# First K product ahead of the other projections, batch 0 normalised tile by tile, second residual sum in smaller pieces, one bias product in a post-LN decoder layer

**Profile.** How to read it: one execution, slowest core, us unless ns; L and a number is a source line. 1 busy time by engine, 2 the same in 40 slices (tenths; PEclk the granted TensorE clock), 3 DMA queues, 4 the chain that set the end, 5 groups by cost and what they waited for, 6 DMA issues and landing times. The chain is left out here.

```text
span 117.9 us, 2264 instructions
## 1 busy us (share of the span) xinstructions
PE 104.7 (89%) x856; PEld 71.9 (61%) x856; DVE 86.3 (73%) x211; ACT 70.5 (60%) x105; POOL 28.1 (24%) x42
## 2 busy tenths in 40 slices
PE   4969999989899999999989998969999979999930
PEld 4933567474665665566654554323779968999820
DVE  0545996887299999797798809999956885647572
ACT  4013568967998899848989739879441342244200
POOL 7303833850592200520020002130001120200021
PEclk9999999999999999999999999999999999999996
DMA  2999999989346683050019200000000000020002
GB/s 72 306 283 372 372 409 387 304 234 207 66 72 133 133 169 62 0 89 6 0 33 200 39 0 0 0 6 0 0 3 0 6 0 0 0 89 0 6 0 89
DMA packets 7882, 12.22 MB, mean 104 GB/s; under 512 B 832, under 2 KB 5184, under 8 KB 7872
## 3 DMA queue, kind: packets, MB, share of 16 engines
q1 hardware_dynamic: 6304, 8.26, 21.0%
q0 software_dynamic: 1280, 3.80, 17.1%
q10 hardware_dynamic: 288, 0.02, 0.2%
HBM read 7.75 MB, written 0.52 MB: 70 GB/s over the span
## 5 line engine op out<-in xcount | busy, mean ns | idle before, releaser
L497 ACT ACTIVATE weights<-ps,mask_bias 128x1024 f32<-128x1024 f32 x32 | 33.9, 1111 | 6.2 <-PE ps L1049 5.6
L756 DVE TENSOR_SCALAR weights<-weights 128x1024 f32<-128x1024 f32 x32 | 22.5, 712 | 7.8 <-ACT weights L497 7.7
L1062 PE MATMUL ps<-weights,v_sb 128*32 128x256 f32 x256 | 18.0, 387 | 1.5 <-DVE weights L756 1.5
L1062 PEld LDWEIGHTS ps<-weights,v_sb 128*32 128x32 f32 x256 | 6.2, 109 | 11.3 <-issue 5.0
L315 POOL TENSOR_TENSOR rstd<-var_eps,power 128x2 f32<-128x2 f32 x7 | 5.8, 822 | 20.6 <-DVE var_eps L565 20.5
L534 ACT ACTIVATE silu<-ps,col 128x256 f32<-128x256 f32 (+1 forms) x12 | 5.0, 466 | 7.6 <-PE ps L931 7.6
L1049 PE MATMUL ps<-q_high,k_high 32*128 32x512 f32 x64 | 8.1, 492 | 1.5 <-ACT weights L497 1.2
L467 ACT ACTIVATE hidden_high<-silu 128x512 fp32r<-128x512 f32 x6 | 3.8, 631 | 8.0 <-DVE silu L828 5.8
L968 PE MATMUL ps<-w_in_sb,z_t 128*128 128x512 f32 x16 | 7.4, 597 | 0.7 <-DVE z_t L576 0.7
L1049 PEld LDWEIGHTS ps<-q_high,k_high 32*128 32x128 f32 x64 | 3.2, 182 | 7.6 <-issue 7.4
L369 POOL TENSOR_TENSOR rstd<-var_eps,power 128x2 f32<-128x2 f32 x2 | 1.7, 859 | 24.2 <-DVE var_eps L565 24.2
(11 more groups left out here) (148 smaller groups left out, 258.9 us busy)
## 6 DMA issues: line engine op xcount, KB each, us to landing
ctx_sb<-ctx_t SPq DMA_DIRECT2D x2, 512.0 KB, 7.5
gate_sb<-gate_t SPq DMA_DIRECT2D x1, 768.0 KB, 10.0
down_sb<-down_t SPq DMA_DIRECT2D x1, 768.0 KB, 13.8
gate_low<-gate_sb POOLq DMA_DIRECT2D x1, 768.0 KB, 5.8
down_low<-down_sb POOLq DMA_DIRECT2D x1, 768.0 KB, 5.8
row<-rows SPq DMA_DIRECT2D x1, 640.0 KB, 8.6
up_sb<-up_t SPq DMA_DIRECT2D x1, 640.0 KB, 11.2
up_low<-up_sb POOLq DMA_DIRECT2D x1, 640.0 KB, 5.8
```

The costliest lines, as they stand in the source:

```text
L497: nc.scalar.activation(weights[:, (e - 1) % NE], ps[:, k0:k0 + 2, :].rearrange("p a (h s) -> p (a h) s", h=2), ACT.Exp, scale=SCORE_SCALE, ...
L756: nc.vector.tensor_scalar(w, w, E_HIGH, E_LOW, ALU.min, ALU.max).then_inc(clipped, 1)
L1062: last = nc.tensor.matmul(ps[32 * j:32 * (j + 1), bank("pv", b, c), S * half:S * (half + 1)], v_sb[:, b * KT + kt, (2 * c + half) * HG + j ...
```

**Timings so far.**

| what | value |
|---|---|
| time, median of 3 runs | 119.74 us (119.69 to 119.88) |
| time of the profiled execution | 119.68 us |
| its span in the trace | 117.9 us |
| mean granted TensorE clock | 0.992 of full speed |
| busy: TensorE, its weight load | 104.7 us (89%), 71.9 us (61%) |
| busy: VectorE, ScalarE, GpSimd | 86.3 us (73%), 70.5 us (60%), 28.1 us (24%) |
| TensorE busy in 0 to 8 us | 5.29 us |
| TensorE busy in 32 to 72 us | 38.55 of 40 us |
| TensorE busy in 72 to 82 us | 8.37 of 10 us |

**Reference program.**

```python
def attn(X):                     # linear attention by a cosine similarity
    QKV = (layernorm(X) * gamma + beta) @ W_in + b_in
    Q, K, V = split(QKV, 3)
    K, V = rotary(K, 128), rotary(V, 128)
    A = 0.5 * sum_over_tokens(K / norm(K) * V / norm(V)) + 0.5
    return (A[:, None, :] * Q) @ W_out + b_out + X
def xattn(h, ctx, mask):         # 16 heads of 16, 512 context tokens
    q, k, v = h @ Wq.T + bq, ctx @ Wk.T + bk, ctx @ Wv.T + bv
    s = clip(where(mask, clip(q @ k.T / 4, -50, 50), -10000), -50, 50)
    p = softmax(s); p = p / (p.sum() + 1e-8)
    d = min(max(residual_scale, 0), 0.3) * ((p @ v) @ Wo.T + bo)
    return (d - mean(d)) / sqrt(var(d) + 1e-5) * ln_gamma + ln_beta
def ffn(x):                      # inner size 704, ternary weights with scales
    g, u = (x @ gate_w.T) * gate_s, (x @ up_w.T) * up_s
    return (silu(g) * u) @ down_w.T * down_s
x = layernorm(x + attn(x))
x = layernorm(x + xattn(x, ctx, mask))
x = layernorm(x + ffn(x))
```

**Patch.**

- The first K product (`first_k(0)`) goes ahead of the K/V projection, in two halves, between the transposes of the two tiles. Its weights and context are loaded right behind the first x tile; the context of batch 0 comes in two halves, the second x tile over ScalarE's queue. Later loads are reordered, and the row of biases is split in two.
- Batch 0's moments, root, normalisation, transposes and scaling are done for each tile alone, in banks of their own.
- The warm-up is 11 matmuls on a zeroed tile that VectorE writes, not 20 transposes of the identity.
- The order of head jobs on TensorE changes: `first_k(1, [0])` ahead of the similarity, `kv_proj(1, 1)` ahead of `q_proj(0, 0)`, `first_v(2)` ahead of the first scores. ScalarE takes K ahead of the squares.
- VectorE's work on the second sum of batch 0 starts a step earlier and is cut in smaller pieces over steps 5 to 11 of batch 1; `turn_pv(1, 0)` moves from step 12 to 15; `x2t` of batch 0 gets bank 2.
- The output bias is added by one product with two rows (high and low part together) for each tile, where two products with one row stood. The products of the heads wait for each head pair alone.
- In the feed-forward part `hidden_low(0, 1)` goes ahead of `gated(0, 2)`.

```diff
--- before.py
+++ after.py
@@ -40,13 +40,13 @@
 V_TILES = {(0, 0): (0,), (0, 1): (1,), (0, 2): (2, 3), (1, 0): (0, 1), (1, 1): (2, 3)}
-WARM_UP = 20
+WARM_UP = 11
 
...
 
-C_GAMMA, C_BETA, C_BIN, C_BQ, C_BK, C_GS, C_US, C_RS, C_HALF = 0, 2, 4, 6, 8, 10, 16, 22, 23
-NCOL = 25
+C_GAMMA, C_BETA, C_BIN, C_BQ, C_BK, C_GS, C_US, C_RS, C_HALF, C_PART = 0, 2, 4, 6, 8, 10, 16, 22, 23, 25
+NCOL = 27
 
@@ -72,7 +72,7 @@
                 5: [(("q", 1, 0), 5), (("q", 1, 1), 4)], 6: [(("v", 1, 1), 6)]}.get(w, [])
-    return {1: [(("delta", 0), 7)], 6: [(("x2t", 0), 6)]}.get(w, [])
+    return {1: [(("delta", 0), 7)], 6: [(("x2t", 0), 2)]}.get(w, [])
 
@@ -88,10 +88,10 @@
     jobs = [
-        (("zt", 0, 0), [0]), (("zt", 0, 1), [7]), (("kv", 0, 0), [2]), (("kv", 0, 1), [3]), (("k", 0, 0), [1]),
-        (("aq", 0), [4]), (("a", 0), [7]), (("k", 0, 1), [3]), (("zt", 1, 0), [5]), (("zt", 1, 1), [6]), (("y", 0), [0]),
-        (("kv", 1, 0), [2]), (("v", 0, 0), [7]), (("x1t", 0), [6]), (("v", 0, 1), [4]), (("q", 0, 0), [5]),
-        (("kv", 1, 1), [7]),
+        (("zt_first", 0, 0), [0]), (("zt_first", 0, 1), [7]), (("k", 0, 0), [1]), (("zt_first", 1, 0), [5]),
+        (("zt_first", 1, 1), [6]), (("kv", 0, 0), [2]), (("kv", 0, 1), [3]), (("aq", 0), [4]), (("k", 0, 1), [3]),
+        (("a", 0), [7]), (("zt", 1, 0), [5]), (("zt", 1, 1), [6]), (("y", 0), [0]), (("kv", 1, 0), [2]), (("v", 0, 0), [7]), (("v", 0, 1), [4]), (("x1t", 0), [6]), (("kv", 1, 1), [7]),
+        (("q", 0, 0), [5]), (("v", 0, 2), [4]),
     ]
@@ -102,7 +102,7 @@
     jobs += scores_of(0)
-    jobs += [(("v", 0, 2), [4]), (("q", 0, 1), [5])]
+    jobs += [(("q", 0, 1), [5])]
     for u in range(B * UNITS):
...
@@ -187,19 +187,21 @@
         silu = sb("silu", [P, 2, 2, S])
+        warm = kv_prod[:, 0, 0, 0:P]
         delta = turned[:].rearrange("p t a r -> p t (a r)")
...
         loaded = {n: sem(f"loaded_{n}") for n in
-                  ("x0", "x1", "col", "row", "late_row", "cos", "sin", "mask", "ctx0", "ctx1", "wk", "wv",
+                  ("x0", "x0_next", "x1", "col", "row", "out_row", "late_row", "cos", "sin", "mask", "ctx0", "ctx0_next", "ctx1", "wk", "wv",
                    "w_kv", "w_q", "w_out", "wq", "wo", "gate", "up", "down", "lb")}
...
         mask_ready = sem("mask_ready")
+        warm_ready = sem("warm_ready")
         res_ready = sem("res_ready")
...
@@ -267,15 +270,17 @@
             x_v = x.rearrange("(t p) d -> p t d", p=P)
-            sp.dma_start(x_sb[:, batch(0, TT)], x_v[:, batch(0, TT)]).then_inc(loaded["x0"], 16)
+            sp.dma_start(x_sb[:, 0], x_v[:, 0]).then_inc(loaded["x0"], 16)
+            sp.dma_start(wk_sb[:], by_chunk(wk_t)).then_inc(loaded["wk"], 16)
+            sp.dma_start(ctx_sb[:, 0, batch(0, T)], by_chunk(ctx_t)[:, 0, batch(0, T)]).then_inc(loaded["ctx0"], 16)
+            sp.dma_start(ctx_sb[:, 1, batch(0, T)], by_chunk(ctx_t)[:, 1, batch(0, T)]).then_inc(loaded["ctx0_next"], 16)
             sp.dma_start(w_in_sb[:, :, D:], by_chunk(w_in)[:, :, D:]).then_inc(loaded["w_kv"], 16)
-            sp.dma_start(row[:, 0:R_BV], rows[:, 0:R_BV].to_broadcast([P, R_BV])).then_inc(loaded["row"], 16)
-            sp.dma_start(x_sb[:, batch(1, TT)], x_v[:, batch(1, TT)]).then_inc(loaded["x1"], 16)
+            sp.dma_start(row[:, 0:R_BOUT], rows[:, 0:R_BOUT].to_broadcast([P, R_BOUT])).then_inc(loaded["row"], 16)
+            sp.dma_start(w_in_sb[:, :, 0:D], by_chunk(w_in)[:, :, 0:D]).then_inc(loaded["w_q"], 16)
             sp.dma_start(cos[:], rope_cos.rearrange("(t p) d -> p t d", p=P)).then_inc(loaded["cos"], 16)
             sp.dma_start(sin[:], rope_sin.rearrange("(t p) d -> p t d", p=P)).then_inc(loaded["sin"], 16)
-            sp.dma_start(wk_sb[:], by_chunk(wk_t)).then_inc(loaded["wk"], 16)
-            sp.dma_start(ctx_sb[:, :, batch(0, T)], by_chunk(ctx_t)[:, :, batch(0, T)]).then_inc(loaded["ctx0"], 16)
-            sp.dma_start(w_in_sb[:, :, 0:D], by_chunk(w_in)[:, :, 0:D]).then_inc(loaded["w_q"], 16)
+            sp.dma_start(x_sb[:, batch(1, TT)], x_v[:, batch(1, TT)]).then_inc(loaded["x1"], 16)
+            sp.dma_start(row[:, R_BOUT:R_BV], rows[:, R_BOUT:R_BV].to_broadcast([P, D])).then_inc(loaded["out_row"], 16)
             sp.dma_start(w_out_sb[:], by_chunk(w_out)).then_inc(loaded["w_out"], 16)
@@ -306,7 +311,7 @@
             nc.gpsimd.memset(v_sb[:, :, :, HD:], 1.0 + PROB_EPS).then_inc(v_ones, 1)
-            nc.gpsimd.memset(one_row[:].bitcast(F32), 1.0).then_inc(one_row_ready, 1)
+            nc.gpsimd.memset(one_rows[:].bitcast(F32), 1.0).then_inc(ones_ready, 1)
             pool.wait_ge(const_ready, 1)
@@ -314,7 +319,11 @@
                                         ALU.pow).then_inc(rstd_ready, 1)
-            inverse_root(0)
+            for t in range(TT):
+                uses[0] += 1
+                pool.wait_ge(var_ready, uses[0])
+                nc.gpsimd.tensor_tensor(rstd[:, 0, t:t + 1], var_eps[:, 0, t:t + 1], power[:, 0:1],
+                                        ALU.pow).then_inc(rstd_ready, 1)
             def cross_terms(b, t):
@@ -383,6 +392,7 @@
             act.dma_start(col[:], cols).then_inc(loaded["col"], 16)
+            act.dma_start(x_sb[:, 1], x.rearrange("(t p) d -> p t d", p=P)[:, 1]).then_inc(loaded["x0_next"], 16)
             act.dma_start(mask_sb[:], mask_cols).then_inc(loaded["mask"], 16)
@@ -404,6 +414,11 @@
 
+            def first_z_scale(t):
+                act.wait_ge(*filled("zt_first", t, 0))
+                nc.scalar.activation(z_t[:, 0, P * t:P * (t + 1)], ps[:, bank("zt_first", t, 0), 0:P],
+                                     ACT.Identity, scale=col[:, C_GAMMA:C_GAMMA + 1],
+                                     bias=col[:, C_BETA:C_BETA + 1]).then_inc(*take("zt_first", t, 0))
             def z_scale(b):
...
@@ -468,10 +483,11 @@
             act.wait_ge(loaded["col"], 16)
-            z_scale(0)
+            first_z_scale(0)
+            first_z_scale(1)
+            take_k(0, 0)
             square_norms(0, 0)
             square_norms(0, 1)
-            take_k(0, 0)
             take_aq(0)
@@ -576,6 +592,22 @@
                                         ALU.mult, ALU.add).then_inc(*take("zt", b, 1))
+            def first_moments(t):
+                dve.wait_ge(loaded["x0_next" if t else "x0"], 16)
+                link(nc.vector.bn_stats(stats[:, 0, t, :], x_sb[:, t, :]))
+                link(nc.vector.bn_aggr(mean_var[:, 0, t, :], stats[:, 0, t, :]))
+                nc.vector.tensor_scalar(var_eps[:, 0, t:t + 1], mean_var[:, 0, t, 1:2], 1.0, EPS,
+                                        ALU.mult, ALU.add).then_inc(var_ready, 1)
+                roots[0] += 1
+            def first_normalise(t):
+                dve.wait_ge(rstd_ready, t + 1)
+                nc.vector.tensor_scalar(z[:, t, :], x_sb[:, t, :], mean_var[:, 0, t, 0:1], rstd[:, 0, t:t + 1],
+                                        ALU.subtract, ALU.mult).then_inc(z_ready[0], 1)
+            def first_z_scale(t):
+                dve.wait_ge(*filled("zt_first", t, 1))
+                nc.vector.tensor_scalar(z_t[:, 1, P * t:P * (t + 1)], ps[:, bank("zt_first", t, 1), 0:P],
+                                        col[:, C_GAMMA + 1:C_GAMMA + 2], col[:, C_BETA + 1:C_BETA + 2],
+                                        ALU.mult, ALU.add).then_inc(*take("zt_first", t, 1))
             def tokens_in(b):
@@ -591,7 +623,7 @@
             def first_residual(b):
-                dve.wait_ge(loaded["row"], 16)
+                dve.wait_ge(loaded["out_row"], 16)
                 for t in range(TT * b, TT * (b + 1)):
@@ -674,15 +706,23 @@
                 last.then_inc(down_scaled, 1)
-            def bo_low():
+            def split_bo():
                 dve.wait_ge(bo_high_ready, 1)
-                nc.vector.tensor_tensor(bo_hl[1][:], row[0:1, R_BO:R_BO + D], bo_hl[0][:],
-                                        ALU.subtract).then_inc(bo_low_ready, 1)
-
-            tokens_in(0)
+                link(nc.vector.tensor_scalar(row[0:2, R_BO:R_BO + D], row[0:2, R_BO:R_BO + D],
+                                             col[0:2, C_PART:C_PART + 1], None, ALU.mult))
+                nc.vector.scalar_tensor_tensor(out=bo_parts[:], in0=bo_high[:], scalar=col[0:2, C_PART + 1:C_PART + 2],
+                                               in1=row[0:2, R_BO:R_BO + D], op0=ALU.mult,
+                                               op1=ALU.add).then_inc(bo_parts_ready, 1)
+
+            nc.vector.memset(warm, 0.0).then_inc(warm_ready, 1)
+            first_moments(0)
+            first_moments(1)
+            first_normalise(0)
+            dve.wait_ge(loaded["col"], 16)
+            first_z_scale(0)
+            first_normalise(1)
+            first_z_scale(1)
             constants()
-            tokens_out(0)
-            z_scale(0)
             dve.wait_ge(loaded["row"], 16)
@@ -705,9 +745,9 @@
             v_bias(0, 1)
+            kv_bias(1, 1)
             split_q_high(0, 0)
             split_q_low(0, 0)
```

(103 more changed lines are left out.)

**Forecast.** The prediction took TensorE to bound the kernel nearly everywhere behind its first microseconds. From 119.74 us it took 0.3 (head), 0.6 (second sum) and 0.6 (bias) to reach 118.2 us, range 117.2 to 119.4.

**Outcome.** Change in run time: +2.0%.

The changed kernel takes 122.06 us (median of four runs, 121.53 to 122.95), the one before 119.81 us in the same comparison; the ratio is 1.0195, with an interval of 1.0129 to 1.0261. It is slower by 2.25 us, where a gain of 1.5 us had been forecast. The profiled execution took 122.34 us, with a span of 120.3 us. TensorE was busy for 106.7 us where it had been for 104.7, with fewer products.

The account below looks back on a forecast made before the run.

Parts of the forecast that it names:

- the head: First K product moved ahead of batch 0's K/V projection, last V product ahead of the first scores: gain 0.3 us.
- the second sum: Smaller VectorE pieces remove a 1.06 us TensorE idle, later PV transpose gives about 0.4: gain 0.6 us net of ScalarE.
- the bias products: Four output bias products fall away, 0.2 us each of TensorE's pace: 0.8 us, of which 0.6 counted.
- first way to slower: Start of the head: K's loads delay the projection's weights, chain some 2 us late, 120.3 us; slower in all 0.10.
- the end of the head: Last V product, about 2 us, goes ahead of the first scores; exponentials then start at about 29.7 us, before at 29.95.
- second way to slower: TensorE's clock drops in the gap behind the shorter warm-up, chain some 2 us late, 120.3 us; slower in all 0.10.

**Why the change made the kernel slower, and where the forecast went wrong.**

The change was forecast to gain 1.5 us (0.3 in the head, 0.6 from the second sum, 0.6 from the bias products) and lost 2.25 us. The main cause of the measured loss is one PSUM bank: the K/V projection of batch 1's second tile was moved ahead of the first Q product, while it kept bank 7, which the first V product had filled just before. TensorE idled 1.33 us until VectorE had added the V bias, and the Q product, the split of q, the first scores and their exponentials all stood behind it. With only this projection in bank 0 the kernel took 118.3 to 119.1 us at full clock, where the changed kernel had taken 121.5: about 2.8 us. By the medians of all runs it is 1.6 us (120.49 for 122.06), as four of its ten runs, with a fallen clock and not traced, took 121.8 to 124.4 us. A second cause is nearly as large in the runs that it strikes: in three of the four runs of the changed kernel TensorE's clock had fallen, which costs 1.7 us. The account, for runs at full clock (a mean granted clock of 0.985 or more) and for runs with a fallen one, is

| part | full clock, us | fallen clock, us | from |
|---|---|---|---|
| all behind the head | -2.0 | -2.0 | head of before with the rest of the change 117.8, before 119.8, both at full clock |
| front of the head | +0.95 | +0.95 | the same with the new front and the old end of the head: 118.75, at full clock |
| fall of the clock | 0 | +1.7 | that kernel with a fallen clock, median of nine: 120.45 |
| bank 7 at the head's end | +2.8 | +1.9 | changed kernel: 121.53 (one run), 122.34 (median of three) |
| sum | +1.75 | +2.55 | measured: 121.53 and 122.34 less 119.81, or +1.7 and +2.5 |

The 2.25 us between the medians lie between the two columns. The bank's row leans on single runs at full clock, and it varies: with seven transposes put ahead of the similarity the changed kernel took 119.96 and 121.61 us at full clock, and the same with the old end of the head 118.38 and 118.66. In the traces the second scores start 8.3 us behind the transposes of x with the old end of the head, 8.2 with bank 0, 10.35 in the changed kernel and 10.9 with the seven transposes, so 2.1 to 2.7 us late.

Point by point:

- The forecast had the K/V projection still start at about 8 us, as its weights would land near 7.5. It started at 8.85 us. The weights landed at about 8.4 us (issued at 2.61, 5.8 us to landing), and TensorE was busy with the second half of the K product, from 7.99 us, until it began. So the moved K product and the later weights each kept it from starting at 8; in the trace with bank 0 it was the weights that ended its wait, at 9.23 us. VectorE's chain behind it, and with it the similarity, came 0.77 us later (16.64 for 15.87). This is the forecast's own first way to slower, the loads for K delaying the projection's weights, with 0.8 us where it had put 2.
- The forecast did not expect the 1.96 us of the K product back in full, as the similarity waits for VectorE's chain, and put about 1 us of idle time there. This was right in kind and too mild: the idle time was 1.60 us. With the old end of the head restored, the similarity started at 16.73 us and the y product, on which the next norm depends, at 19.19, where the old front had them at 15.86 and 18.05: the front cost 0.95 us, and the forecast gave the head a gain of 0.3.
- The step that failed is the end of the head, a wait that the forecast put at nothing without a reason. It looked at the V product moved ahead of the first scores, put the first exponentials at 29.7 us, and passed over the projection moved ahead of the Q product and over its bank. The exponentials began at 34.27 us, and at 30.84 with the old end of the head at full clock. In the order of before the same bank did no harm, since the Q product ran while the bias emptied it.
- The wait costs more than its 1.33 us. Late by that much, VectorE's split of q can meet GpSimd's DMA issue and cross terms. In the trace of the changed kernel the first `q_high` took 901 ns, not 341. In the trace of the changed kernel with seven transposes added in the earlier gap, at full clock, the two `q_low` instructions took 717 and 1348 ns, not 480, and TensorE idled 0.84 us more. The `q_low` instructions read two tensors from SBUF. The Trainium skill, "SBUF — State Buffer", section "Who interferes with whom", says that a VectorE instruction with two SBUF inputs contends with a GpSimd instruction that reads SBUF; the durations of `q_low` here agree with it. One run of that kernel took 119.96 us and was not traced, so how often they meet stays open.
- The forecast's second way to slower was a fall of the clock in the gap behind "the shorter warm-up". The clock did fall, but neither there nor for that reason. The 11 matmuls are 22 instructions and took 5.06 us (4.40 in one other trace), where the 20 transposes had taken 4.53 us, so the warm-up was not clearly shorter. The fall, 17.4 to 20.8 us at 0.50, came behind the new 1.60 us gap ahead of the similarity. Its size: the K half 1.91 us for 1.02, the transposes 1.09 for 0.66, the y product 2.13 for 1.89, together 1.6 us. In the kernel with the old end of the head the clock fell in nine of ten runs with the gap open, and in none of four with all but 0.29 us of it filled by transposes, the warm-up being the same. Holding the clock alone did not mend the kernel: with seven transposes in the gap and the bank as changed, a run traced at full clock took 121.6 us. The kernel before has no such gap and fell in 9 of 26 runs, at a cost of 1.2 us; what starts the fall there was not traced.
- The second sum was to give 0.6 us. Its gap of 1.06 us went, and the delay of the scores against before shrank by 0.92 us across it (3.81 to 2.89 us). The later transpose of the PV result gave back 0.62, as 0.77 us of waiting for `x_low` shows; 0.4 had been forecast. So the net was 0.3 us, half of the forecast.
- Four bias products fewer were to give 0.6 us. The delay against before shrank by 0.31 us at the first pair (4.24 to 3.93) and by 0.25 at the second (3.51 to 3.26): 0.56 us, about as forecast.
- The forecast left out `hidden_low(0, 1)` ahead of `gated(0, 2)`. The kernel before waits 0.74 us for that piece and 0.22 us for `x_low` later, the changed one for neither, and the delay against before shrank by 0.89 us there (3.26 to 2.37). This is why the parts behind the head gave 2.0 us and not 1.2; it was not run by itself.

**What to carry to other kernels.**

When a product is moved in the order of a busy engine, look up who last owned its PSUM bank and when that owner's reader will be done: a bank that was free by luck of the old order turns into a wait on the chain. Another bank cured it here with one number, in the runs at full clock. Work put early into idle time gains only if what bounds the next stage is TensorE. Here the chain over VectorE bounded it, so a gap of 1.60 us opened behind, and the clock could fall after it. And time the pieces of such a change apart, as a gain of 2.0 us was hidden here under a loss of 4.3.

**What the runs showed of the hardware.**

- Behind 1.60 us of idle time and the start of the similarity, whose eight products have one column each, TensorE's clock stood at 1.2 GHz, not 2.4, from 17.4 to 20.8 us in the trace of the changed kernel. With 0.83 us of idle time there it did so in a second trace, from 18.2 to 21.6 us. With the gap of 1.60 us open the mean clock was below 0.985 in 18 of 24 runs of three kernels; with 12 small transposes in the gap it held in four of four runs. The Trainium skill, "TensorE: Matmul & The Clock Gate", section "What's actually happening", states that the clock has only these two levels; the slices at 0.50 and 1.00 agree, and the values between belong to slices in which it changed.
- The first products after the start are slow although 1.00 is granted in the record: 20 transposes of the identity took 4.53 us, 0.23 us each, and twelve such transposes at 14.8 us took 1.47 us, 0.12 us each. The 22 instructions of the changed warm-up took 5.06 us, and 4.40 in one trace.
- VectorE instructions ran long beside work of GpSimd: `q_low` (two tensors read) 717 and 1348 ns for 480, and also ones that read one tensor, `q_high` 901 ns for 341 and, in the kernel before at 31.55 us, a clip of weights 1.62 us, where the next ones took 0.68. Which of GpSimd's jobs it was, and why some meet and others do not, stays open.
